# Sixteen graphs through eight blocks: from two lanes with filler matmuls to three lanes without

**Profile.** The page is one execution under the profiler, slowest core; times in us unless marked ns, Lnnn a source line. Parts: engine busy times, 40 slices in busy tenths (PEclk is TensorE's granted clock), DMA queues, the critical chain, the costliest instruction groups (busy, mean ns, idle before and its releaser), DMA issues.

```text
span 3325.0 us, 63136 instructions
## 1 busy us (share of the span) xinstructions
PE 3186.7 (96%) x24992; PEld 2271.8 (68%) x24992; DVE 2205.0 (66%) x6966; ACT 1787.2 (54%) x3341; POOL 630.2 (19%) x788
## 2 busy tenths in 40 slices
PE   8899999999999999999999999999999999999999
PEld 5766667666676666667666676666667666666687
DVE  3566667676676766667666676676767676676654
ACT  2346465474646647465574646546465564646534
POOL 0002212031121302212031121302112130121302
PEclk9989999999999999999999999999999999999999
DMA  3000000000000000000000000000000000000000
GB/s 136 1 6 3 17 7 1 23 1 20 5 17 7 1 23 1 17 8 5 19 2 20 4 17 7 1 23 1 20 4 17 7 1 20 1 4 4 1 8 5
DMA packets 28775, 40.72 MB, mean 12 GB/s; under 512 B 1344, under 2 KB 17728, under 8 KB 28224
## 3 DMA queue, kind: packets, MB, share of 16 engines
q1 hardware_dynamic: 28480, 36.67, 3.5%
HBM read 28.28 MB, written 4.19 MB: 10 GB/s over the span
## 4 chain that ended last, share of the span: by engine, by line
PE 72%; DVE 14%; ACT 9%; issue 3%; POOL 1%; DVEq 0%
PE ps L445 59%; ACT scratch L1074 6%; PE ps L909 6%; DVE scratch L1393 4%; DVE scratch L1387 3%; PE ps L454 2%; DVE scratch L1879 2%; DVE scratch L1896 1%; PE ps L1062 1%; POOL scratch L2105 1%; DVE scratch L1390 1%; ACT adjf L1074 1%; PE ps L617 1%; ACT xT L1074 1%; ACT L1074 1%
## 5 line engine op out<-in xcount | busy, mean ns | idle before, releaser
L1074 ACT ACTIVATE scratch<-scratch 128x512 f32<-128x512 f32 (+4 forms) x832 | 567.6, 694 | 139.1 <-DVE scratch L1879 69.1
L445 PE MATMUL ps<-xT,weights_sb 128*128 128x512 f32 x1152 | 565.8, 601 | 7.3 <-ACT xT L1074 7.2
L445 PE MATMUL ps<-scratch 128*128 128x128 f32 (+6 forms) x4608 | 529.1, 379 | 27.1 <-ACT adjf L1074 6.6
L2105 POOL TENSOR_SCALAR scratch<-scratch 128x512 f32<-128x512 f32 x512 | 347.4, 696 | 975.0 <-DVE scratch L1886 975.0
L445 PE MATMUL ps<-weights_sb,scratch 128*128 128x128 f32 (+3 forms) x3840 | 489.3, 277 | 1.4
L445 PEld LDWEIGHTS ps<-weights_sb,scratch 128*128 128x128 f32 (+3 forms) x3840 | 438.3, 182 | 51.4 <-issue 39.3
L445 PEld LDWEIGHTS ps<-scratch 128*128 128x128 f32 (+5 forms) x4608 | 340.6, 160 | 127.0 <-issue 62.6
L1074 ACT ACTIVATE scratch<-ps 128x512 f32<-128x512 f32 (+2 forms) x384 | 212.1, 561 | 330.3 <-PE ps L445 213.7
L2088 POOL TENSOR_TENSOR rstd<-ve,minus_half 128x4 f32<-128x4 f32 x126 | 128.8, 1022 | 1232.1 <-DVE ve L1390 1230.5
L1879 DVE CUSTOM_DVE_ANT_0 scratch<-ps,nomask 128x512 f32<-128x512 f32 x512 | 334.3, 684 | 41.5 <-PE ps L445 40.4
L909 PE MATMUL ps<-weights_sb,scratch 128*128 128x128 f32 x2048 | 308.3, 278 | 29.9 <-ACT adjf L1074 7.8
(11 more groups left out here) (167 smaller groups left out, 4547.8 us busy)
## 6 DMA issues: line engine op xcount, KB each, us to landing
adj<-adj SPq DMA_DIRECT2D x16, 1024.0 KB, 5.8
weights_sb<-weights SPq DMA_DIRECT2D x1, 4605.0 KB, 18.9
x_in<-x SPq DMA_DIRECT2D x16, 256.0 KB, 2.8
scratch<-scratch SPq DMA_DIRECT2D x32, 128.0 KB, 2.3
out<-x SPq DMA_DIRECT2D x16, 256.0 KB, 2.5
scratch<-raw SPq DMA_DIRECT2D x1, 1645.0 KB, 22.3
weights_sb<-weights SPq DMA_DIRECT2D x1, 499.0 KB, 6.0
scratch<-raw SPq DMA_DIRECT2D x1, 384.0 KB, 5.0
```

The costliest lines, as they stand in the source:

```text
L445: return pe.matmul(o, lhsT, rhs, start=start, stop=stop, **k)
L1074: return act.activation(o, a, func, **k)
L2105: pool.tensor_scalar(p, p, cut(g, G3_RI + n, 1), 1.0, ALU.mult, ALU.mult).then_inc(s["att_p"], 1)
```

**Timings so far.**

- median of three runs: 3,326.07 us (3,326.05 to 3,329.3)
- span of the profiled execution: 3,325.0 us
- instructions: 63,136
- PE busy: 3,186.7 us (96%), 24,992 matmuls
- PEld busy: 2,271.8 us (68%)
- DVE busy: 2,205.0 us (66%)
- ACT busy: 1,787.2 us (54%)
- POOL busy: 630.2 us (19%)
- HBM traffic: 28.28 MB read, 4.19 MB written

**Task.**

```python
x = x + gated_graph_conv(ln(x), adj)   # g0: 3 steps of  h = GRU(adj.T @ (h @ W[k]), h)
x = x + moe_ffn(ln(x))                 # f0: 8 experts 128 -> 256 -> 128, top 2 by a router
x = x + graph_attention(ln(x), adj)    # g1: softmax(leaky_relu(f_i + f_j) + mask) @ (x @ W), then elu
x = x + slice_attention(ln(x))         # f1: 8 heads, 64 slices, attention among the slices
x = x + mean_conv(ln(x), adj)          # g2: x @ Wu + mean of the neighbours' x @ Wm
x = x + mamba2(ln(x))                  # f2: convolution, scan in chunks of 128
x = x + graph_mha(ln(x), adj)          # g3: 2 layers of masked attention, 4 heads
x = x + routed_ffn(ln(x))              # f3: only the upper half of the nodes, 128 -> 512 -> 128
```

**Patch.**

`thirds` takes the place of `halves`. In pass h lane "a" (g0) works on graph h, lane "e" (f0, g1, f1, g2) on graph h-1, and lane "l" (f2, g3, f3) on graph h-2; there are 18 passes in place of 17, and each engine's string is made anew, with one of its own for each of the first two and last two passes. No string holds "w" or a digit any more. Lane a has bank 2 alone, lane e banks 0 and 1, lane l banks 3 to 7 as before. g0 gets its own columns, mask, scratch and statistics, single, and `x` has three buffers; the layernorm ahead of g0 moves from the end of f1 into g0. So that they live with fewer banks, g0, the f0 experts, g1, f1 and g2 are put in another order. In g1 the separate matmul with `g1_wa1` goes: its column is joined to the weights (129 columns).

```diff
 LANES = 2
+X_BUFFERS = 3
-PE_FIRST = (...)
-PE_LAST = (...)
 PE_TURNS = (
-    "ee7777eeeeelelleleleelelllllleee...
+    ("ppaaaaaaaaaaaaaaaaaaaaaaaaaaaaaaaaaaa"),
+    ("aeaeeeeaeeaaaeaeeeeeeeeeeeeeeee...
+    ("llllelallllaeleleaeaallaalllllll...
+    ("lllelllllleeeellellellellllellle...
+    ("llllllllllllllllllllllllllllllll...
 )
-        PS, EP, LP = [banks[0:4], banks[4:8]], banks[0:3], banks[3:8]
+        XTA = sb("xT_first", [P, N])
+        MASK = sb("mask_first", [P, T, N])
+        SA = sb("scratch_first", [P, 4 * N])
+        EP, AP, LP = banks[0:2], banks[2], banks[3:8]
...
-        def halves(turns, early, late, first=None, last=None, prepare=None, keep=None, keep_bank=None):
-            for h in range(graphs + 1):
-                run = {"e": phase(early, h) if h < graphs else iter(()), "l": phase(late, h - 1) if h else iter(()),
-                       "p": prepare() if prepare and not h else iter(())}
-                for turn in turns if 0 < h < graphs else (last if h else first) or "":
-                    if turn == "w":
-                        keep(h)
-                    elif turn.isdigit():
+        def thirds(turns, stages, prepare=None, keep_bank=None):
+            for h in range(graphs + 2):
+                run = {lane: phase(stages[n], h - n) if 0 <= h - n < graphs else iter(()) for n, lane in enumerate("ael")}
+                run["p"] = prepare() if prepare and not h else iter(())
+                for turn in turns[min(h, 2) if h < graphs else h - graphs + 3]:
+                    if turn.isdigit():
                         keep_bank(int(turn))
                     else:
                         next(run[turn], None)
...
                 def g0_messages(g, k):        # TensorE
...
-                    mm(ep(0), W("g0_whh")[:, tile(2)], h[:, :]).then_inc(s["gate_psum"], 1)
-                    yield
-                    mm(ep(2), W("g0_whh")[:, tile(0)], h[:, :], stop=False)
...
+                    mm(ap(), W("g0_whh")[:, tile(2)], h).then_inc(s["gate_psum"], 1)
+                    yield
+                    pe.wait_ge(*done("hn_ready", g, k))
                     for t in range(T):
                         if t:
                             yield
-                        last = mm(ep(1), rows[t], AF[g][:, t, :], start=t == 0, stop=t == T - 1)
+                        if k == 0:
+                            pe.wait_ge(*done("masks_ready", g, t))
+                        last = mm(ap(), rows[t], MASK[:, t, :], start=t == 0, stop=t == T - 1)
                     last.then_inc(s["aggr_psum"], 1)
...
                 def g0_gates(g, k):           # TensorE
                     yield
                     pe.wait_ge(*done("aggr_ready", g, k))
-                    mm(ep(2), wgi[:, tile(0)], ag, start=False).then_inc(s["gate_psum"], 1)
-                    yield
-                    mm(ep(1), wgi[:, tile(2)], ag).then_inc(s["gate_psum"], 1)
-                    yield
-                    mm(ep(0), wgi[:, tile(1)], ag, start=False).then_inc(s["gate_psum"], 1)
+                    mm(ap(), W("g0_whh")[:, tile(0)], h, stop=False)
+                    yield
+                    mm(ap(), wgi[:, tile(0)], ag, start=False).then_inc(s["gate_psum"], 1)
+                    yield
+                    pe.wait_ge(*done("r_ready", g, k))
+                    mm(ap(), wgi[:, tile(2)], ag).then_inc(s["gate_psum"], 1)
+                    yield
+                    pe.wait_ge(*done("u_ready", g, k))
+                    mm(ap(), W("g0_whh")[:, tile(1)], h, stop=False)
+                    yield
+                    mm(ap(), wgi[:, tile(1)], ag, start=False).then_inc(s["gate_psum"], 1)
...
-                def f0_hidden(g, e):
-                    for k in range(2):
-                        if e:
-                            yield
-                            pe.wait_ge(*done("hid_ready", g, 2 * e - 2 + k))
-                        mm(ep(k), W("f0_w1")[:, tile(2 * e + k)], XT[g][:, :]).then_inc(s["hid_psum"], 1)
+                def f0_hidden(g, e, k):
+                    yield
+                    if e or k:
+                        pe.wait_ge(*done("hid_ready", g, 2 * e + k - 1))
+                    mm(ep(0), W("f0_w1")[:, tile(2 * e + k)], XT[g][:, :]).then_inc(s["hid_psum"], 1)
...
                 def g1_project(g):
-                    mm(ep(0), M("g1_wa2"), XT[g][:, :]).then_inc(s["fj_psum"], 1)
-                    yield
                     for t in range(T):
                         if t == T // 2:
                             yield
-                        mm(ep(1, D, P, t * D), XT[g][:, tile(t)], W("g1_w"))
-                        last = mm(ep(2, P, P, t * P), XT[g][:, tile(t)], M("g1_wa1"))
-                    last.then_inc(s["wh_psum"], 1)
+                        last = mm(ep(t // 2, D + 1, P, t % 2 * 256), XT[g][:, tile(t)], M("g1_wf")[:, 0:D + 1])
+                        if t % 2:
+                            last.then_inc(s["wh_psum"], 1)
+                    yield
+                    pe.wait_ge(*done("wh_ready", g))
+                    mm(ep(0), M("g1_wa2"), XT[g][:, :]).then_inc(s["fj_psum"], 1)
...
-                def keep(h):
-                    for _ in range(2):
-                        pe.matmul(ep(0, P) if h else lp(3, P, P, 384), ident_bf[:, :], ident_bf[:, :], start=True, stop=True)
...
-                halves(PE_TURNS, (g0, f0, g1, f1), (g2, f2, g3, f3), PE_FIRST, PE_LAST, prepare, keep, keep_bank)
+                thirds(PE_TURNS, ((g0,), (f0, g1, f1, g2), (f2, g3, f3)), prepare, keep_bank)
...
                 def f1(g):                    # VectorE
                     yield from f1_mix(g)
-                    yield from next_layernorm(g) if g + LANES < graphs else idle(4)
                     yield from f1_end(g)
```

More of the change, by code:

```diff
@@ L96 @@
[L96 to L100, removed]
+    ("aa"),
+    ("aeea"),
+    ("lleeaal"),
+    ("lelle"),
+    ("lll"),
 )
 PE_TURNS = (
[L103 to L106, removed]
+    ("ppaaaaaaaaaaaaaaaaaaaaaaaaaaaaaaaaaaa"),
@@ L171, in build @@
         XIN = [sb(f"x_in{b}", [P, T, D]) for b in range(LANES)]
-        XLN = [sb(f"x_in_ln{b}", [P, T, D]) for b in range(LANES)]
-        X = [sb(f"x{b}", [P, T, D]) for b in range(LANES)]
+        XLN = sb("x_in_ln", [P, T, D])
+        X = [sb(f"x{b}", [P, T, D]) for b in range(X_BUFFERS)]
         XN = [sb(f"xn{b}", [P, T, 132]) for b in range(LANES)]
@@ L200, in cut, with ap @@
             return SC[b][0:rows, at:at + n]
-        def ps(b, i, n=512, rows=P, at=0):
-            return PS[b][i][0:rows, at:at + n]
+        def ap(n=512, rows=P, at=0):
+            return AP[0:rows, at:at + n]
         def ep(i, n=512, rows=P, at=0):
@@ L212, in tile, with first_column, spread @@
             return slice(t * n, (t + 1) * n)
[L214 to L220, removed]
+        def first_column(tiled):
+            return tiled.rearrange("p (t n) -> p t n", n=P)[:, :, 0]
+        def spread(a, axis, shape):
+            return a.unsqueeze(axis).to_broadcast(shape)
         ident = W("ident")
-        G0_M, G0_AG, G0_R, G0_Z, G0_U = (512 * k for k in range(5))
+        G0_M, G0_AG, G0_R, G0_Z, G0_U = 0, 0, N, 2 * N, 3 * N
         F0_HID, F0_LG, F0_GT, F0_EQ, F0_RK, F0_SEL, F0_LS, F0_S, F0_TH, F0_GATE, F0_GATET = (
@@ L273, in _ @@
                 v.memset(minus_half[:, :], -0.5)
[L275 to L292, removed]
                 for b in lanes:
                     v.memset(XN[b][:, :, D:132], 1.0)
+                v.memset(ones_bf[:, :], 1.0)
+                v.memset(bias_parts[:, :], 0.0)
                 v.wait_ge(loaded, 32)
                 v.tensor_copy(ident_bf[:, :], ident)
[L297 to L300, removed]
+                v.tensor_tensor(M("g0_brz"), W("g0_bih")[:, 0:2], W("g0_bhh")[:, 0:2], ALU.add).then_inc(first_step, 1)
+                v.wait_ge(first_step, 1)
                 v.tensor_scalar(M("g0_brz"), M("g0_brz"), 0.5, None, ALU.mult)
@@ L343, in build @@
         s.update({f"{name}{b}": sem(f"{name}{b}") for name in per_lane for b in lanes})
+        stored = [sem(f"stored{b}") for b in range(X_BUFFERS)]
         def done(name, g, k=0):
@@ L376, in build, with mid @@
         G0, F0, G1, F1, G2, F2, G3, F3 = range(8)
-        NEXT = "next"
-        def norm(n, g):
-            order = (F0, G1, F1, NEXT, G2, F2, G3, F3) if g + LANES < graphs else (F0, G1, F1, G2, F2, G3, F3)
-            return order.index(n)
-        XIN, XLN, X, XN, XT, ADJ, AF, NM, SC, stats, mv, ve, rstd = (
-            per * (graphs // LANES) for per in (XIN, XLN, X, XN, XT, ADJ, AF, NM, SC, stats, mv, ve, rstd))
-        def idle(turns):
-            for _ in range(turns):
-                yield
+        XIN, XN, XT, ADJ, AF, NM, SC, stats, mv, ve, rstd = (
+            per * (graphs // LANES) for per in (XIN, XN, XT, ADJ, AF, NM, SC, stats, mv, ve, rstd))
+        X = [X[g % X_BUFFERS] for g in range(graphs)]
+        def mid(at, n=N):
+            return SA[:, at:at + n]
         def phase(stages, g):
```

(117 more changed lines are left out.)

405 lines of the change are left out of this document (198 added, 207 removed).

**Estimate beforehand.** The prediction took TensorE's own work to bound the full pass. Fourteen full passes of 178 us (2,492), 535 us for the ends and 45 us for low clock there summed to 3,072 us, range 2,970 to 3,200.

**Outcome.** Change in run time: -4.1%.

| | before | after |
|---|---|---|
| median | 3,326.33 us (3,326.05 to 3,329.3) | 3,188.51 us (3,186.51 to 3,193.33) |
| ratio | 1 | 0.9586, 95% interval 0.9573 to 0.9599 |
| span of the profiled execution | 3,325.0 us | 3,184.7 us |
| instructions | 63,136 | 50,770 |
| PE busy | 3,186.7 us (96%) | 2,878.6 us (90%) |

The kernel became 4.1% faster. Both medians are over four runs. I had forecast 3,072 us with a range of 2,970 to 3,200: the time lies inside, 11 us from its upper end. Of the forecast gain of 254 us, 138 came.

What follows compares the result with a forecast made beforehand.

Steps and rivals of the forecast that it cites:

- Direction: Whole kernel: faster, chance 0.90, as two in-order chains do not always offer TensorE work.
- The removal of the filler: Steady stage: 20.7 us of TensorE's busy time, 290 matmuls, is filler; its own matmuls fill only 170 us.
- The middle lane: Lane that sheds g0, gains g2 and has two PSUM banks in place of three: 150 us alone.
- TensorE bounds the pass: Full pass: TensorE's own 170 us, less about 1, exceeds VectorE's 136 and the middle lane's 150.
- The length of a full pass: Each of fourteen full passes: 178 us, with TensorE over 95% busy by its own work; together 2,492 us.
- TensorE's own work: Full pass: 170 us of TensorE matmuls without filler, less about 1 us for the dropped g1_wa1 matmuls.
- The waits: Full pass: three sources of work keep TensorE over 95% busy in a pass of 178 us.
- The lower clock after that wait: Low clock was priced only at the ends, 45 us; steady passes at 0.79 appeared only in the slower case.
- The ends: First and last passes: 70, 150, 165 and 150 us, together 535, plus 45 us for matmuls at a low clock.
- The strongest way to slower: Steady passes: few banks make them latency-bound, TensorE below 85%, clock 0.79, time 3,590 us; slower had chance 0.09.

**Why the prediction was right, and which term was too small.**

**Direction, right: two in-order chains did not offer TensorE enough work.** The main cause of the gain is the three lanes with the order of work that goes with them: the old kernel without any filler took 3,446.8 us and the new one, also without, 3,188.5, 258 us less. In a steady stage the old one without filler left TensorE idle for 22.7 of 205 us, the new one for 11.7 of 187. Less idle time is 11 of the 18 us that a pass became shorter; less time lost to the lower clock gave about 4.4 and less work on TensorE about 2.5. How much of this three lanes would give with the order inside the blocks left as it was, no run shows.

**The removal of the filler, judged only half right.** I had said that the 20.7 us of filler in a stage merely stood in idle time. Most of it did, and it also earned something that I priced only for the ends: with the stage fillers removed the old kernel's stage grew from 198.8 to 204.7 us and the kernel slowed to 3,414.9; with all removed, to 3,446.8. So the change is two opposite effects: three lanes for two, 258 us less without filler; and no filler, 120 us more on two lanes. It gave 138 us net. On three lanes filler is worth 55 us (3,133.2 us with filler put into the new kernel's waits).

**The middle lane, right.** I estimated 150 us for f0, g1, f1 and g2 on two PSUM banks. With the late lane left out a pass lasted 151.9 us, at a clock of 0.88. Two banks did not make the pass.

**TensorE bounds the pass, right but for its head.** 4.4 us of filler in the middle of each full pass (one with all three lanes at work, 14 of the 18) lengthened it by 4.3 us, to 191.1, whereas the same filler at its head cost nothing.

**The length of a full pass, the term that was too small: 178 predicted, 186.8 measured.** I had 169 us of work (190.8 us busy less 20.7 of filler, less 1 for dropped matmuls), TensorE busy with it for 95% of the time, hence 9 us of waits, and no lower clock. The runs show 173.3 us of work, 11.6 of waits and 1.9 lost to the lower clock. Over 14 passes the 8.8 us are 123 us. The ends came out 10 us below their forecast, and the device time lies 3.8 us above the span: together the miss of 116.5 us (3,188.5 against 3,072).

- TensorE's own work, 4.3 us of the 8.8. In a pass of 185.2 us with filler at its head and the clock at 1.00 TensorE was busy for 177.6 us, and everything but the 76 fillers covers 173.3. My subtraction was the error: fillers scattered through the old stage overlap the real matmuls beside them in the profile, whose matmul ends are modelled. There the fillers alone cover 20.7 us and everything else 175.8, 196.5 in sum, but both together only 191.6. So 4.9 us were taken off twice, and the change saved about 2.5 us of work and not 1.
- The waits, 2.6 us of it. I had allowed 9 us without saying where. One wait of 4.8 us stands at the head of every pass, and the others come to about 7 us. Three lanes do not help where they all turn over together: g2's result goes through a layernorm on VectorE and GpSimd to f2, and the last matmuls in TensorE's string before it are f3's. With the layernorm moved ahead of f3's last adds the wait fell from 4.83 to 3.09 us and the pass from 186.8 to 185.9.
- The lower clock after that wait, 1.9 us of it. I had put low clock only into the ends. The six matmul instructions behind the wait took up to 5.49 us, with the granted clock at 0.50, and 2.84 in a pass with filler in the wait and the clock at 1.00. Half of a slow stretch of 7 to 10 us would be 3.5 to 5 us; the loss was smaller because part of the stretch lies in the wait itself (2.6 us of a stretch of 10 us, by a granted clock of 0.70 in the 4.4 us before the transposes), and because at full clock TensorE waits a little longer for the other engines. Filler in the wait brought 3,188.5 to 3,169.9 us.

That the time still fell inside the range of 2,970 to 3,200 us is the work of a wide range: of the 254 us forecast, 138 came.

**The ends, right in sum.** I had 535 us and 45 for the low clock there, 580 together; they took 570. That the sum fits is in part luck, since the split was off: g0 alone took 91 us and not 70, and the pass with middle and late lane 187 and not 165, the other two 138 and 155 (150 each predicted). Filler at the ends alone gave 37 us back, so 45 was a fair price.

**The strongest way to slower, seen but small.** I had feared that fewer banks would make the passes latency-bound, with TensorE below 85% busy and a clock of 0.79. TensorE is 94% busy in a full pass; the clock did fall there, but for 7 to 10 us, and its mean is 0.98.

**What to carry to other kernels.**

Here a third in-order chain, with its new order of work, was worth more than all the filler (258 us against 120), but it did not make filler needless. After such a change look for the one point in each pass where all chains turn over, and put matmuls that nobody reads only into that wait: here 4.4 us of filler cost nothing in the wait and 4.3 us elsewhere. The fastest version keeps the three lanes and fills the head of each pass and the two passes at each end: 3,133.2 us, and 3,131.9 with g0's masks on ScalarE, 5.8 and 5.9% below the kernel before and 1.7 and 1.8% below the change. To get TensorE's own work from a profile with filler, do not subtract the filler's busy time (170.1 us here); take the time that all the other matmuls cover in the same trace (175.8 us). A run without the filler does not show it either: the clock fell, and it read 182.1 us. And when a chain is moved forward to shorten a wait, look at what its engine did in between: with filler in place the moved layernorm made the pass 0.4 us longer, because VectorE then stood idle for GpSimd and the next layernorms came late.

**What the runs showed of the hardware.**

A wait of 4.8 us between dense matmuls was followed by a stretch at the lower clock in each of the full passes, and so was one of 2.7 us (six matmul instructions in up to 5.49 us both times); with 0.6 us left of the wait, the same instructions took 2.84 us in the eight passes that had no slow stretch, though six of fourteen still had one of 3.4 us. A slow stretch costs less than its length suggests when the engine is idle in part of it and when other engines would have made it wait at full clock: here 2.4 us of about 10. Matmuls of filler that stand between real ones overlap them in the profile: 20.7 and 175.8 us of busy time were 191.6 us together.
